# All steps in one stretch, the second pair's first load in the setup, six memsets moved

## The diff under test

- The three windows become one, so that the two meetings inside the work fall away; the last one, at the end, stays.
- The first load of the second pair, a quarter, is issued by SP in the setup, once the last quarter of the first pair has been packed.
- At the head of the steps stand now the scaling of the first pair, the packing of that quarter, the second load of the second pair, and then the sorting ("fetch") of the third pair, which stood first before.
- The six memsets of POOL (`constants`) run behind the last scaling of the first pair's second graph layer, not ahead of its first.

```diff
@@ -227,15 +227,9 @@
 
 def windows(pairs):
 
-    done = [("fetch", 0), ("fetch", 1)] + [(kind, 0, q) for kind in ("load", "xc", "embed") for q in range(4)]
-    early = [("fetch", 2)]
-    out = [(0, early + [st for st in window(-9, 0, pairs) if st not in done + early])]
-    at = 0
-    while at < pairs:
-        last = at + UNROLL >= pairs
-        out.append((at, window(2 * at, 2 * pairs + 9 if last else 2 * (at + UNROLL), pairs)))
-        at += UNROLL
-    return out
+    done = [("fetch", 0), ("fetch", 1), ("load", 1, 0)] + [(kind, 0, q) for kind in ("load", "xc", "embed") for q in range(4)]
+    early = [("hs", 0, 0), ("hs", 0, 1), ("xc", 1, 0), ("load", 1, 1), ("fetch", 2)]
+    return [(0, early + [st for st in window(-9, 2 * pairs + 9, pairs) if st not in done + early])]
 
 
 ROTATING = ("s", "embed", "gw", "gagg", "mx", "mrow", "ot", "obt", "wo", "xt", "qk", "v", "gate", "l1", "l2", "wt", "wb", "l3",
@@ -427,6 +421,9 @@
                             for b in range(2):
                                 fetch_rows(sp, slice(2 + b, 3 + b), 1, b, sorted_sem[1])
                     sp.wait_ge(sorted_sem[1], FETCHES)
+                    sp.wait_ge(packed_sem, 8)
+                    for b in range(2):
+                        load_quarter(sp, 1, b, 0, quarter_sem)
 
                 @block.gpsimd
                 def _(pool):
@@ -802,6 +799,8 @@
                     kind = st[0]
                     if kind == "xc":
                         _, p, quarter = st
+                        if init and st == ("xc", 1, 0):
+                            pool.wait_ge(quarter_sem, 5 * X_LOADS)
                         counted(pool, x_dma, nth, ("load", p, quarter), X_LOADS)
                         filled(pool, turn, embed_last[st])
                         for b in range(2):
@@ -813,13 +812,13 @@
                         emptied(pool, turn, ("embed", p, 2 * half + 1))
                         filled(pool, turn, ("gw", p - 1, 3, 1))
                         pool.tensor_tensor(HT[:, c], HE[:, c], dinv[:, c], ALU.mult).then_inc(hs_done, 1)
-                        if init and st == ("hs", 0, 1):
-                            pool.wait_ge(hs_done, 2)
-                            constants()
                     elif kind == "relu" and st[2] < 2:
                         c = slice(st[3] * GHALF, (st[3] + 1) * GHALF)
                         counted(pool, ht_relu, nth, st)
                         pool.tensor_tensor(HT[:, c], HT[:, c], dinv[:, c], ALU.mult).then_inc(ht_scaled, 1)
+                        if init and st == ("relu", 0, 1, 1):
+                            pool.wait_ge(ht_scaled, 4)
+                            constants()
                     elif kind == "ln":
                         _, g, which = st
                         counted(pool, mean_ready, nth, ("mean", g, which))
```

## What the kernel has to compute

```python
p = x.reshape(64, 3, 28, 8, 28, 8).transpose(0, 2, 4, 1, 3, 5).reshape(64, 784, 192)
h = p @ W_embed + b_embed + sin_positional_encoding(784, 64)[None]
for i in range(3):
    hw = h @ W_gcn[i]
    agg = hw * snorm
    agg = agg.at[:, dst].add(hw[:, src] * enorm)     # grid neighbours
    h = relu(agg + b_gcn[i])
h = concatenate([h @ W_out + b_out, txt], axis=1)    # 64 x 861 x 64
h = h + attn(layernorm(h))                           # 4 heads of 16, softmax over 861 tokens
h = h + ffn(layernorm(h))                            # shared MLP + top 2 of 4 experts
```

## Baseline

| what | value |
|---|---|
| median of 3 runs | 4932.01 us (4928.61 to 4933.14) |
| profiled execution, its own time | 4926.7 us |
| its span | 4924.8 us |
| PE busy | 4716.8 us, 96% of the span |
| DVE, ACT, POOL busy | 3192.5, 3001.4, 1678.4 us |
| chain that ended last, by engine | PE 75%, DVE 11%, ACT 7%, DMA 2% |
| share of PE in 40 slices of the span | 7599999999999999999999999999999999999997 |

### Profiler output for the unedited kernel

One profiled execution on the slowest core, in us unless ns is written; L12 is line 12 of the kernel. 1 busy time (PEld: TensorE's weight loads), 2 busy tenths in 40 slices (PEclk: granted clock), 3 DMA queues, 4 the chain that ended last, 5 costly groups with the idle time before them and its releaser, 6 DMA issues.

```text
span 4924.8 us, 80913 instructions
## 1 busy us (share of the span) xinstructions
PE 4716.8 (96%) x29262; PEld 3129.6 (64%) x29262; DVE 3192.5 (65%) x7342; ACT 3001.4 (61%) x6165; POOL 1678.4 (34%) x1678
## 2 busy tenths in 40 slices
PE   7599999999999999999999999999999999999997
PEld 5466666666666666666666666666666666666654
DVE  3366666666666667666667666667666667666663
ACT  2256666666666666666656666666666666656665
POOL 1224234333334333333333333333333333423322
PEclk9799999999999999999999999999999999999998
DMA  3432433433333333343332343333343343343220
GB/s 106 94 78 78 89 85 77 88 78 74 86 86 83 80 84 72 82 86 82 80 86 69 84 86 83 80 86 74 79 89 83 77 89 74 82 86 72 34 48 6
DMA packets 193397, 385.98 MB, mean 78 GB/s; under 512 B 74986, under 2 KB 118634, under 8 KB 193002
## 3 DMA queue, kind: packets, MB, share of 16 engines
q1 hardware_dynamic: 191978, 379.91, 34.1%
q10 hardware_dynamic: 1024, 0.89, 0.1%
HBM read 309.13 MB, written 109.26 MB: 85 GB/s over the span
## 4 chain that ended last, share of the span: by engine, by line
PE 75%; DVE 11%; ACT 7%; issue 2%; DMA 2%; POOL 1%; ACTq 0%; SPq 0%; DVEq 0%; another core or an unknown queue 0%; POOLq 0%
PE ps L1234 15%; PE ps L1224 13%; PE ps L1246 12%; PE ps L1278 9%; DVE neg_max_halves L1011 8%; PE ps L1296 6%; PE ps L1334 4%; ACT probs L896 4%; PE ps L1355 3%; PE ps L1269 3%; PE ps L367 2%; PE ps L1284 2%; PE ps L1323 2%; PE ps L1302 1%; DMA image_rows<-image_by_row 1%
## 5 line engine op out<-in xcount | busy, mean ns | idle before, releaser
L1011 DVE TENSOR_REDUCE neg_max_halves<-ps 123x1 f32<-123x432 f32 (+1 forms) x3584 | 2001.4, 599 | 764.1 <-PE ps L1246 748.7
L896 ACT ACTIVATE probs<-ps 123x432 f32<-123x432 f32 x3584 | 1691.3, 542 | 659.8 <-PE ps L1224 623.1
L1246 PE MATMUL ps<-k_stack,q_stack 96*123 96x432 f32 x3584 | 1291.6, 395 | 38.8 <-DMA k_stack<-qk_scratch 22.3
L1224 PE MATMUL ps<-q_stack,k_stack 97*123 97x432 f32 x3584 | 1252.3, 394 | 54.3 <-ACT probs L896 12.6
L1246 PEld LDWEIGHTS ps<-k_stack,q_stack 96*123 96x123 f32 x3584 | 637.4, 186 | 419.6 <-issue 273.2
L1224 PEld LDWEIGHTS ps<-q_stack,k_stack 97*123 97x123 f32 x3584 | 641.0, 185 | 340.8 <-issue 107.6
L1234 PE MATMUL ps<-probs,v_and_one 123*32 123x432 f32 x7168 | 760.8, 538 | 1.6 <-ACT probs L896 1.6
L959 ACT ACTIVATE hidden<-ps,plain_w 128x432 f32<-128x432 f32 x640 | 400.8, 634 | 148.5 <-PE ps L1296 148.5
L1278 PE MATMUL ps<-adjacency,parts_hi 112*128 112x392 f32 x1344 | 462.0, 344 | 3.3 <-DVE parts_lo L1033 3.2
L1278 PE MATMUL ps<-adjacency,parts_lo 112*128 112x392 f32 x1344 | 458.2, 341 | 0.0
L822 POOL TENSOR_TENSOR nodes_T<-nodes_T,dinv_row 128x392 f32<-128x392 f32 x128 | 131.0, 1024 | 847.3 <-ACT nodes_T L908 846.1
(11 more groups left out here) (158 smaller groups left out, 6232.7 us busy)
## 6 DMA issues: line engine op xcount, KB each, us to landing
image_rows<-image_by_row SPq DMA_DIRECT2D x256, 586.9 KB
q_stack<-qk_scratch SPq DMA_DIRECT2D x256, 216.0 KB, 7.8
k_stack<-qk_scratch SPq DMA_DIRECT2D x256, 216.0 KB, 9.0
image_by_row<-in_x SPq DMA_DIRECT2D x192, 196.0 KB
qk_scratch<-parts_hi SPq DMA_DIRECT2D x64, 432.0 KB, 2.9
qk_scratch<-parts_lo SPq DMA_DIRECT2D x64, 432.0 KB, 3.6
out<-tokens SPq DMA_DIRECT2D x64, 215.2 KB
tokens_next<-in_txt SPq DMA_DIRECT2D x64, 19.2 KB
```

What stands on the lines that cost most here:

```text
L896: act.activation(P[:, (g * 2 * NB + unit) % SLOTS, h, :], T[0:BLK, 0:HW], ACT.Exp, scale=SCALE).then_inc(free[r], 1)
L1011: v.tensor_reduce(NM[:, qb * HEADS + h, half:half + 1], T[0:BLK, 0:keys], AX.X, ALU.max, negate=True).then_inc(free[r], 1)
L1224: mm = pe.matmul(T[0:BLK, 0:cn], KS[:, g % 2, h, kb * BLK:(kb + 1) * BLK], QS[:, g % 2, h, c0:c0 + cn], start=True, stop=True)
L1246: mm = pe.matmul(T[0:BLK, 0:cn], QS[0:SHIFT_ROW, g % 2, h, qb * BLK:(qb + 1) * BLK], KS[0:SHIFT_ROW, g % 2, h, c0:c0 + cn], start=True, st ...
```

## Forecast, written ahead of the run

PE was taken to bound nearly the whole span, so idle time removed reaches the end whole. Start 9.2, meetings 6.8 and 5.5, and clock 3.4 sum to 24.9 us: 4932.0 - 24.9 = 4907 us, range 4898 to 4917.

## Measured

Faster: a run takes 0.5% less time than it did.

| | before | after |
|---|---|---|
| median of 6 runs | 4928.89 us (4925.46 to 4933.14) | 4903.81 us (4899.74 to 4908.86) |
| span of the profiled execution | 4924.8 us | 4898.1 us |
| PE busy in it | 4716.8 us | 4715.7 us |

The ratio is 0.995, with a 95% interval of 0.9937 to 0.9963: 25.1 us faster, 18 to 31 us by the interval. PE's busy time is the same within 1.1 us, so what left the span is idle time of PE, but for that 1.1 us, the balance of some stretches at a lower clock that went and others that came.

The account below looks back on a forecast made before the run.

Parts of the forecast that it names:

- the sum: Whole kernel: start 9.2, first meeting 6.8, middle meeting 5.5, clock behind it 3.4, together 24.9 us off 4932.0.
- PE sets the time behind the start: Nearly the whole span: PE busy in over nine tenths of all slices but the first three and last.
- First meeting, 6.8 us: Ahead of the first image's attention: PE idles 6.79 us while the DMA queue waits for transfers not needed next; all saved.
- Middle meeting, 5.5 us idle and 3.4 us of lower clock: Mid-kernel: saves PE's 5.50 us idle, plus 3.4 us from granted clock 0.83 over the 20 us behind.
- Start, 9.2 us: Second pair's first pack 12.8 us earlier, at about 95.6, less 3.6 us of memsets; second pack's 16.5 us distance stays.
- The step that missed: At the start: six memsets, 3.6 us, formerly in an idle stretch, now right ahead of the second pack on POOL.
- named in the prediction only as a risk: At the start: the fetch (sorting), now beside the second load, might slow it and reduce the gain; no size given.
- The way to be slower: Unbroken stretch: clock 0.83 over some 300 us more costs 51 us, about 4958 us; slower by over 0.2%: chance 0.02.

## Review

### Why the prediction was right

Predicted were 4907 us, 24.9 us less than the 4932.0 known then; measured were 4903.81 against 4928.89, 25.1 us less. The main cause is that the two meetings of all engines inside the work are gone, one ahead of the first image's attention and one in the middle. With the windows joined and nothing else the kernel took 4910.95 us against 4928.02 (0.9965, 0.9952 to 0.9978), 17.1 us of it. All the rest of the change, with the meetings kept, gave 8.7 us (0.9981, 0.9972 to 0.9991). Together these are 25.8, so the parts add up as the sum took them to, within the intervals. That 24.9 and 25.1 lie so close is in part luck: the interval of the gain is 18 to 31 us, and in the two profiles 2.3 us of the 26.7 between the spans lie behind the middle, where nothing was changed.

- **PE sets the time behind the start, so that time taken out reaches the end whole: right.** From the third pair to the middle the kernels took 2200.05 us before and 2199.98 after; the lead of 16.6 us at the third pair was 16.6 us at the middle, 2200 us later. (PE's row of 40 slices was misread: its third slice is a 9, so two slices and not three stand out at the start. Nothing hangs on it.)
- **First meeting, 6.8 us, the idle time of PE: right.** The time from the second pair's first scaling of nodes to the third pair's fell from 142.41 to 135.12 us, 7.3 us, of which 6.6 are idle time of PE. With the windows joined alone it fell by 5.3, of which the idle time is 6.4; PE's busy time rose by 1.1 there. So the idle time is the meeting's, and the busy time around it moves by some 2 us from profile to profile.
- **Middle meeting, 5.5 us idle and 3.4 us of lower clock, together 8.9: right in kind, 1.1 us too large.** One pair across it took 154.20 us before and 146.40 after, 7.8 us. With this meeting alone put back it took 154.70. Both parts are the meeting's: PE stood for 6.11 us and was granted 0.83 over the 20 us behind that gap, while without the meeting the clock stayed at 1.00. Each was a little too large: the two had been put at 5.5 and 3.4 us, and PE's idle time fell by 5.2 us and its busy time by 2.6 (146.27 to 143.63, the same 904 matmuls).
- **Start, 9.2 us: right in size, 9.3 us in the profile, but partly by luck.** The second pair's first quarter was to be packed at 95.6 us and was at 96.76, 1.2 us late. The second quarter was to be packed 20.1 us behind it (16.5 as before, and 3.6 for the memsets) and was 18.7 us behind it, 1.4 us early. The two misses cancel. Of the 11.7 us that the first pack gained, 4.9 are the load's place in the setup and 6.8 the new order of the steps, with the load ahead of the fetch: with the load taken out of the setup and put at the head of the steps the pack came at 101.66 us, and it had come at 108.42 before the change. In that kernel the second pair's first scaling came at 192.65 us, 8.0 us later than in the changed kernel and only 1.3 ahead of the kernel before, 3.1 of the 8.0 lost in graph layers at a clock of 0.57 to 0.58.
- **The step that missed: that the memsets behind the graph layer take 3.6 us from the start's gain.** They do stand ahead of the second pack, but with them put back it came only 2.0 us earlier, the third no earlier (131.81 and 131.68 us), and the time stayed (4900.59 us against 4903.81, inside the spread). The third pack has two limits of the same size. One is the memsets, which put off the third load to 117.25 us, and it then takes 13.67 us. The other is the sorting of the third pair's rows: with the memsets away the load goes out at 115.58 and takes 15.46 us beside those transfers. With the memsets away and the sorting behind the third load, the third pack came at 129.24, 2.4 us earlier than in the changed kernel, and of that 0.9 us was left at the second pair's first scaling and 0.1 at the third's. So the memsets alone cost nothing; the sum held because the sorting, named in the prediction only as a risk, would have cost the same.
- **A thing that the prediction left out at the start: the clock.** The same first steps brought the second pair's first scaling to 184.63 us in the changed kernel and to 189.26 and 189.29 in the two kernels with a meeting put back, since PE was granted 0.63 to 0.80 between 92 and 108 us there and 1.00 in the changed kernel's profile. So, set against the one profile of the kernel before, the start's gain was 4.6 us in two profiles and 9.3 in another. The changed kernel's times run over 9 us, from 4899.74 to 4908.86, which this would fit; but those of the kernel before run over 10 us too (4923.64 to 4933.47 in 18 runs), and that any of them has this cause is not shown.
- **The way to be slower, a clock held down by the unbroken stretch: it did not come.** The mean granted clock was 0.984 before and after.

Across the middle, a clock below full rate is seen only where PE stood at the meeting and in the matmuls right behind it; in the first graph layers the same steps were granted it in one run and not in another, with PE busy for 5.06 of the 8 us ahead in both. The Trainium skill, page "TensorE: Matmul & The Clock Gate", section "Part 1: The HAM clock gate (the "warmup" mystery)", says that the array runs at 1.2 GHz when it has been idle and at 2.4 GHz once busy, and that the point of the change differs between runs of one kernel. The traces agree with both: with the middle meeting put back PE stood for 6.11 us, was granted 0.50 in its first 3.2 us behind that gap and 1.00 again from 2560 us on; and the first graph layers had 0.65 in one run and 1.00 in another.

### What to carry to other kernels

A meeting of all engines cost here the idle time of the engine that sets the pace, 5 to 7 us, and at the middle one 2.6 us of slow clock behind the gap. Look in the timeline for the first instruction behind it and its releaser, and ask which of the transfers that it waits for the next work needs. A cut at a round place in the order of steps can fall amid a batch of transfers, behind five of eight here, and then the meeting waits for those five and holds back the other three.

A step on the chain is not yet worth its own length: when the memsets, on the chain with 3.6 us, were moved off it, a second limit of the same size (the sorting of the third pair's rows) stood behind it and nothing was gained. And what was gained by lifting both was mostly gone at the next transfers. Follow a lead from landmark to landmark before it is put in the sum.

### What the runs showed that was not expected

- The 28 matmuls of the first graph layer, the same steps, took 7.08 us in one profile and 5.25 us in another, at a granted clock of 0.71 over these matmuls against 1.00. With the second layer, slow as well (0.54 against 1.00 over 6 us of it), it moved all that followed by 4.6 us, half of what the start changes bring.
- The kernel before had a low clock there too, behind a gap of its own making: PE stood for 13.99 us, waiting for POOL, which stood at the late first pack, and was granted 0.51 between 108 and 116 us. So part of what the earlier load brings at the start may be the clock; how much, no run separates.
- Issuing the six DMAs of the fetch took SP 4.15 us in the kernel before, where they stood first, and 13.72 us in the changed kernel, right behind a load. In the kernel with the memsets back the issues are told apart: three took 0.65 to 0.67 us each, the fourth 8.55 us, the last two 1.45 and 1.44. What a DMA costs the engine that issues it depended here on what the queue already held, and every later DMA of the queue waits with it.
